# Target attention on eight cores: one early visit a group to later code of TensorE, and a new order of scores, maxima and weighted sums

## The edit

The history is transposed in five pieces a group in place of four (the last group had five already). VectorE takes the maximum after the first piece of the next group and transposes the probabilities after the second. TensorE does the scores of every group in two pieces, steps 0 to 8 and 8 to 13, with pieces of the previous group's weighted sum between them. The visits are one ahead of the loop, one in each of the first six groups, and one in the last group's scores; there are landings 2 to 10 in place of 2 to 6. In the last group the weighted sum of group 6 is cut at steps 4 and 10 in place of 4 and 8. Of the 16 copies of A1's weights, ScalarE does 4 and VectorE 5 (before 6 and 3), and ScalarE does 2 of them ahead of B1's exponential (before 3). The transpose of the last group's sums goes into a bank of `ps_scores` in place of `ps_trans`, and waits for A1's exponential in place of a copy. A variant that was switched off (`PAIRED = 0`) is removed.

```diff
-    TURNED = [LOADS] * WHOLE + [[(0, 2), (2, 4), (4, 8), (8, 11), (11, T)]]
+    TURNED = [[(0, 2), (2, 4), (4, 8), (8, 11), (11, T)]] * GROUPS
-    VISITED = {0: [3, 4], 1: [5, 6]}
...
-        return {A1: COPIES[0:6], B1: COPIES[0:5]}.get(u, COPIES[0:8])     # ScalarE
+        return {A1: COPIES[0:4], B1: COPIES[0:5]}.get(u, COPIES[0:8])
-        return {A1: COPIES[6:9], B1: COPIES[5:10]}.get(u, [])             # VectorE
+        return {A1: COPIES[4:9], B1: COPIES[5:10]}.get(u, [])
...
+        def trans_columns(g):
+            return ps_scores[A1 % 2][:, 0:P] if g == GROUPS - 1 else ps_trans[:, 0:P]
...
-            for g in range(1, WHOLE - 1):
-                first, second, third, fourth = TURNED[g]
+            for g in range(1, WHOLE):
+                first, second, *rest = TURNED[g]
                 transpose_rows(g, *first)
+                take_max(g - 1)
                 transpose_rows(g, *second)
-                take_max(g - 1)
-                transpose_rows(g, *third)
                 transpose_probs(g - 1)
-                transpose_rows(g, *fourth)
+                for t0, t1 in rest:
+                    transpose_rows(g, t0, t1)
...
             first, second, third, fourth, fifth = TURNED[G1]
+            take_max(G2)
             transpose_rows(G1, *first)
-            take_max(G2)
+            transpose_probs(G2)
             transpose_rows(G1, *second)
-            transpose_probs(G2)
             transpose_rows(G1, *third)
...
             normalize_ctx(WHOLE - 2)
+            copy_ctxT(WHOLE - 2)
             exponential(A1)
-            copy_ctxT(WHOLE - 2)
-            copy_weights(A1, 0, 3)
+            copy_weights(A1, 0, 2)
             exponential(B1)
-            copy_weights(A1, 3)
+            copy_weights(A1, 2)
...
             def transpose_ctx(g):
                 wait_ctx_rows(pe, g)
-                if g >= 1:
+                if g == GROUPS - 1:
+                    pe.wait_ge(exp_ready, A1 + 1)
+                elif g >= 1:
                     pe.wait_ge(ctxT_copied, g)
...
-            for u in range(WHOLE - 1):
+            visit(3)
+            for u in range(WHOLE):
+                if u >= 1:
+                    weighted(u - 1, 0, 6)
+                if u in (2, 4):
+                    landing({2: 2, 4: 5}[u])
                 if u == WHOLE - 2:
                     project(0)
-                for n in VISITED.get(u, []):
-                    visit(n)
-                scores(u, 0, T)
-                if u >= 2:
-                    landing(u)
+                scores(u, 0, 8)
                 if u >= 2:
                     transpose_ctx(u - 2)
-                if u >= 1:
-                    weighted(u - 1, 0, 7)
-                    if u < WHOLE - 2:
-                        pe.wait_ge(xT_ready, turned_until(u + 1, 8))
-                    weighted(u - 1, 7, T)
-            landing(WHOLE - 1)
-            scores(WHOLE - 1, 0, 8)
-            scores(WHOLE - 1, 8, T)
-            transpose_ctx(WHOLE - 3)
-            weighted(WHOLE - 2, 0, T)
+                if u in (3, 5, 6):
+                    landing({3: 4, 5: 7, 6: 8}[u])
+                if 1 <= u < WHOLE - 1:
+                    weighted(u - 1, 6, 9)
+                scores(u, 8, T)
+                if u < WHOLE - 1:
+                    visit(4 + u)
+                if 1 <= u < WHOLE - 1:
+                    pe.wait_ge(xT_ready, turned_until(u + 1, 2))
+                    weighted(u - 1, 9, T)
+                if u in (2, 4):
+                    landing({2: 3, 4: 6}[u])
+            weighted(WHOLE - 2, 6, T)
             scores(A1, 0, 4)
+            visit(10)
+            landing(9)
+            weighted(WHOLE - 1, 0, 4)
             scores(A1, 4, 8)
             transpose_ctx(WHOLE - 2)
-            weighted(WHOLE - 1, 0, 4)
+            weighted(WHOLE - 1, 4, 10)
+            landing(10)
             scores(B1, 8, 11)
-            weighted(WHOLE - 1, 4, 8)
             scores(B1, 11, T)
-            weighted(WHOLE - 1, 8, T)
+            weighted(WHOLE - 1, 10, T)
             weighted(A1, 0, 8)
             weighted(B1, 8, T)
```

More of the change, by code:

```diff
@@ L55, in target_attention @@
     A1, B1 = WHOLE, WHOLE + 1
-    TURNED = [LOADS] * WHOLE + [[(0, 2), (2, 4), (4, 8), (8, 11), (11, T)]]
-    PAIRED = 0
+    TURNED = [[(0, 2), (2, 4), (4, 8), (8, 11), (11, T)]] * GROUPS
     WARM_UPS = 4
-    VISITED = {0: [3, 4], 1: [5, 6]}
     NU = len(UNITS)
@@ L117, in target_attention @@
         ctx_part = [sb(f"ctx_part{n}", [P, D]) for n in range(len(JOINED))]
-        ctx_rows = [sb(f"ctx_rows{k}", [P, 2, D]) for k in range(2)]
+        ctx_rows = [sb(f"ctx_rows{k}", [P, D]) for k in range(2)]
         ctxT = sb("ctxT", [P, GROUPS, TILES * A, H, PAIR])
@@ L382, in join_parts @@
                         dve.wait_ge(part_scaled, done + u - PARTS[g][0])
-                    op = nc.vector.scalar_tensor_tensor(ctx_rows[g % 2][:, 0, :] if last else acc[:], ctx_bank(u),
+                    op = nc.vector.scalar_tensor_tensor(ctx_rows[g % 2][:] if last else acc[:], ctx_bank(u),
                                                         factor[:, u:u + 1], acc[:], ALU.mult, ALU.add)
@@ L500, in normalize_ctx @@
                     act.wait_ge(ctxT_ready, g - 1)
[L501 to L507, removed]
+                nc.scalar.activation(ctx_rows[g % 2][:], ctx_bank(u), ACT.Copy,
+                                     scale=inverse[:, g:g + 1]).then_inc(ctx_by_act, 1)
             def copy_ctxT(g):
                 act.wait_ge(ctxT_ready, g + 1)
[L511 to L518, removed]
+                nc.scalar.copy(ctxT[:, g].rearrange("p n h b -> p (n h b)"), trans_columns(g)).then_inc(ctxT_copied, 1)
             def copy_y(n):
@@ L651, in weighted @@
                 for t in range(s0, s1):
[L652 to L658, removed]
                     for tile in range(TILES):
@@ L668, in transpose_ctx @@
                 wait_ctx_rows(pe, g)
-                if g >= 1:
+                if g == GROUPS - 1:
+                    pe.wait_ge(exp_ready, A1 + 1)
+                elif g >= 1:
                     pe.wait_ge(ctxT_copied, g)
-                for side in range(2 if g < PAIRED else 1):
-                    last = nc.tensor.transpose(ps_trans[:, P * side:P * (side + 1)], ctx_rows[g % 2][:, side, :], ident[:])
-                last.then_inc(ctxT_ready, 1)
+                nc.tensor.transpose(trans_columns(g), ctx_rows[g % 2][:], ident[:]).then_inc(ctxT_ready, 1)
             def project(n):
```

## The computation

```python
# target (2048, 128), history (2048, 200, 128), mask (2048, 200); 4 heads of 32; all weights 128 x 128
q = target @ W_q.T;  k = history @ W_k.T;  v = history @ W_v.T      # split into heads
scores = einsum('bhd,bhld->bhl', q, k) / sqrt(32)
scores = where(mask != 0, scores, -inf)
attn = softmax(scores, axis=-1)
out = einsum('bhl,bhld->bhd', attn, v).reshape(B, 128)
return out @ W_o.T
```

## Baseline

| what | value |
|---|---|
| time, median of 3 | 106.96 us |
| profiled execution, its own time | 107.06 us |
| span of the slowest core (core 0) | 105.1 us |
| spans of the other cores | 102.3 to 104.1 us |
| busy on core 0: PE, DVE, ACT, POOL | 68.8, 76.5, 39.8, 29.2 us |
| DMA share from 27.4 to 82.0 us, core 0 | 0.98 to 1.01 |
| DMA share from 85.3 to 88.0 us, core 0 | 0.25 |
| granted TensorE clock of core 0, 85.3 to 88.0, 88.0 to 92.0, 92.0 to 96.6 us | 0.97, 0.59, 1.00 |

### Profiler output for the unedited kernel

One profiled execution on the slowest core, in us unless ns is written; L12 is line 12 of the kernel. 1 busy time (PEld: TensorE's weight loads), 2 busy tenths in 40 slices (PEclk: granted clock), 3 DMA queues, 4 the chain that ended last, 5 costly groups with the idle time before them and its releaser, 6 DMA issues.

```text
span 105.1 us, 3264 instructions; the slowest of 8 cores (102.3 to 105.1 us)
## 1 busy us (share of the span) xinstructions
PE 68.8 (65%) x1276; PEld 43.1 (41%) x1276; DVE 76.5 (73%) x85; ACT 39.8 (38%) x136; POOL 29.2 (28%) x90
## 2 busy tenths in 40 slices
PE   0042990069400999599499579869985945995951
PEld 0031340012000227438247436634944935794840
DVE  4813859988598625999999997987895996528310
ACT  0017059970244002451460470372354372227421
POOL 5997800000034000430350160061052061063100
PEclk9999999999965558999999999999999997699999
DMA  2989999999999999999999999999999960000001
GB/s 21 265 248 309 306 296 344 328 334 348 357 326 309 367 352 343 304 307 328 311 313 349 343 337 300 345 331 314 328 320 333 311 250 8 6 9 0 6 0 31
DMA packets 5966, 27.14 MB, mean 258 GB/s; under 512 B 832, under 2 KB 1216, under 8 KB 3904
## 3 DMA queue, kind: packets, MB, share of 16 engines
q1 hardware_dynamic: 5952, 26.95, 78.9%
HBM read 26.81 MB, written 0.13 MB: 256 GB/s over the span
## 4 chain that ended last, share of the span: by engine, by line
PE 40%; DMA 21%; issue 17%; DVE 11%; ACT 7%; SPq 1%; DVEq 0%; ACTq 0%
PE ps_scores L632 18%; DMA x<-hist 15%; PE ps_ctx L660 11%; DVE xT L311 8%; DMA x<-consts 5%; ACT keys L535 3%; PE ps_y L703 2%; PE ps_scores L703 2%; DVE probsT L326 2%; PE ps_trans L673 1%; PE ps_y L685 1%; PE ps_scores L624 1%; SPq L231 1%; DVE negmax L316 1%; PE ps_ctx L698 1%
## 5 line engine op out<-in xcount | busy, mean ns | idle before, releaser
L311 DVE STREAM_TRANSPOSE xT<-x 128x2048 f32<-128x2048 f32 (+2 forms) x33 | 59.9, 1837 | 9.1 <-DMA x<-hist 9.1
L632 PE MATMUL ps_scores<-xT,keys 128*32 128x416 f32 (+5 forms) x384 | 30.7, 470 | 9.4 <-DVE xT L311 6.9
L297 POOL COPY weights<-probsT 32x104 f32<-32x104 f32 (+2 forms) x69 | 17.9, 259 | 66.5 <-DVE probsT L326 58.9
L660 PE MATMUL ps_ctx<-x,weights 128*32 128x128 f32 x832 | 25.1, 275 | 1.4 <-ACT weights L476 1.1
L660 PEld LDWEIGHTS ps_ctx<-x,weights 128*32 128x32 f32 x832 | 22.5, 111 | 3.7 <-issue 3.0
L632 PEld LDWEIGHTS ps_scores<-xT,keys 128*32 128x32 f32 x384 | 13.3, 125 | 23.0 <-issue 22.4
L476 ACT COPY weights<-probsT 32x104 f32<-32x104 f32 (+2 forms) x67 | 18.0, 269 | 12.1 <-DVE probsT L326 10.4
L460 ACT ACTIVATE probs<-ps_scores,negmax 128x416 f32<-128x416 f32 (+2 forms) x9 | 5.1, 569 | 33.2 <-DVE negmax L316 33.2
L624 PE MATMUL ps_scores<-masked,picks 128*128 128x416 bf16 (+2 forms) x9 | 3.3, 363 | 13.2 <-issue 13.2
L316 DVE TENSOR_REDUCE negmax<-ps_scores 128x1 f32<-128x417 f32 (+2 forms) x9 | 4.7, 526 | 8.9 <-PE ps_scores L632 8.9
L535 ACT COPY keys<-x 32x128 f32<-32x128 f32 (+1 forms) x20 | 7.3, 366 | 0.3
(11 more groups left out here) (52 smaller groups left out, 37.5 us busy)
## 6 DMA issues: line engine op xcount, KB each, us to landing
x<-hist SPq DMA_DIRECT2D x16, 1024.0 KB, 13.4
x<-hist SPq DMA_DIRECT2D x8, 768.0 KB, 16.7
x<-hist SPq DMA_DIRECT2D x8, 256.0 KB, 15.6
x<-hist_end SPq DMA_DIRECT2D x8, 128.0 KB, 16.6
x<-consts SPq DMA_DIRECT2D x1, 384.0 KB, 5.5
mask_in<-mask SPq DMA_DIRECT2D x1, 200.0 KB, 8.7
yT<-y_out SPq DMA_DIRECT2D x1, 80.0 KB, 1.6
yT<-y_out SPq DMA_DIRECT2D x1, 48.0 KB, 8.0
```

The costliest lines, as they stand in the source:

```text
L297: last = nc.gpsimd.tensor_copy(weights[u % 2][QUAD * a:QUAD * (a + 1), t0:t1, tile, a, :], probsT[u % 2][QUAD * tile:QUAD * (tile + 1), t0 ...
L311: nc.vector.transpose(xT[g % 2][:, t0:t1].rearrange("p t s b j -> p (t s b j)"), x[k][:, t0:t1].rearrange("p t s d -> p (t s d)")).then_in ...
L632: last = nc.tensor.matmul(ps_scores[u % 2][QUAD * tile:QUAD * (tile + 1), span], keys[c][:, b, gc * TILES + tile].rearrange("p a h i -> p ...
L660: op = nc.tensor.matmul(ctx_bank(u)[QUAD * tile:QUAD * (tile + 1), :], weights[u % 2][:, t, tile].rearrange("p a m -> p (a m)"), x[g % XBU ...
```

## Measured

The edit cost 20.3% of the run time.

The changed kernel takes 128.5 us, median of 4 runs (128.12 to 129.07), against 107.0 us before. The ratio is 1.203 (95% interval 1.198 to 1.209). A kernel of this kind has a second, slower state in some of its executions; the ratios here compare executions in the faster state, the medians are taken over all, so a ratio can differ by up to 1% from the quotient of its two medians.

A forecast was written before the change was run, and what follows sets the result against it. History loads were to set the end up to about 86 us, leaving a tail of some 19 us; its gains, less 0.2 us of added costs, were put at about 2.6 us, giving 104.4 us, range 102.8 to 108.5.

The forecast's parts named there:

- the first: Whole loop up to about 86 us: history loads set the pace, so changes to the first seven groups bring nothing.
- buffers come free in time: First seven groups: the condition under which the change was expected to have no effect there; no size given.
- the sum for the tail: Some 19 us after the last load, slowest core: all gains less 0.2 us of added costs, about 2.6 us less.
- The strongest way to the slower side: Single visits cost 3.3 us each under full DMA load; TensorE enters the tail 2 to 5 us behind, about 110 us.
- Single visits are free: TensorE's visits a group apart: each should find its block there and cost little.
- the second visit of a pair waits for a load just begun: First visits, in pairs: this wait was read as the cause of TensorE's idle 6.40 and 6.82 us.
- The stop of 2.38 us in the last group: First part's scores: an unvisited block stops TensorE, VectorE waits 2.10 us; the change takes back 2.0 us.
- Between the last two maxima: Tail: weighted sums of group 6 move ahead of the first part's scores and behind the last ones, some 0.4 us less.
- from the last maximum to the weighted sum of the last group's first part: Tail: ScalarE has one copy less before the first part's product, 0.25 us less.
- Writing the last transpose into another bank: End of the tail: no more wait of 0.50 us for a copy, but rows arrive only shortly before; 0.3 us less.

## Review

### Why the prediction was wrong

**The forecast was 104.4 us with a range of 102.8 to 108.5; the kernel took 128.5 us.** The step that failed is the first: that the loads go on setting the pace until about 86 us, so that nothing the change does to the first seven groups matters. It was said with a condition, that buffers come free in time, and the condition was not checked against the new order. In the changed kernel the loads had to wait for buffers, and when the last had landed, at about 92 us, the core still needed 34 us. The change was read as visits, pieces and a new tail; that a call of the weighted sum moves ahead of the scores was given no cost at all. (The terms of the sum for the tail add up to 2.75 us, where 2.6 was stated; that plays no part in the miss.)

**The main cause is that order.** In its timeline TensorE works in the order of its program. Before, it had a group's scores to do while VectorE, ScalarE and GpSimd made the weights of the previous group. After, it stands at the previous group's weighted sum until those weights are there, and only then starts the scores that the next weights need. Scores, maximum, exponential, transpose, copies, weighted sum and next scores became one circle of 13.65 us, longer than the 10.1 us of loading in a group (an eighth of 26.8 MB at some 330 GB/s). With that one call moved in the kernel before, in five of the groups, and nothing else, the kernel took 121.5 us, 14.5 per cent more. With the scores put first again in the changed kernel, and the landings kept where they were in TensorE's program, it took 106.6 us, 1.6 per cent less than the kernel before, measured beside it at 108.0 us (ratio 0.984, 0.980 to 0.989).

**Why the circle costs so much.** 5.16 us of it are other engines' work, in which TensorE rests, and 8.50 us are its own. After each pause the granted clock is at the lower level of 1.2 GHz for part of the work (0.70 to 0.74 in the mean of the busy stretches). With otherwise useless matmuls in the pause, the rounds that no stop disturbed were 11.0 to 11.2 us: the work of 6 steps of the weighted sum fell from 2.79 to 1.52 us, the scores of 8 steps from 3.14 to 1.93 us. The kernels with such matmuls were no faster as a whole (132.2 us with many small ones, 128.6 us with few large ones): the added instructions brought new stops of TensorE, 6.85 and 4.71 us in the second. So the clock's share of the whole time is an estimate and was not measured: six weighted sums stand behind a pause, and at 2.4 to 2.65 us each that makes some 15 of the 21.5 us; the other 6 are what six rounds of 11.1 us cost against 10.1 us of loading. By it the clock would be how the order costs most of its time, but it is no cause of its own: with the scores first and the landings kept, the mean clock of a core was 0.894 to 0.934, as in the kernel before (0.897 to 0.934). The Trainium skill, page "TensorE: Matmul & The Clock Gate", section "What's actually happening", says that the clock which the engine gets is set by how busy it has been recently; the trace agrees, with the clock at 0.50 for the 2.7 us of work behind an idle time of 4.21 us.

**The danger that was named was another one.** The strongest way to the slower side was given as visits that cost 3.3 us each, with 110 us. They were not it: the changed kernel shows no stop at its visits, and with all of them kept and the scores put first again it took 106.6 us. The kernel before, with its four visits spread one a group, took 106.58 us against 106.93 us (ratio 1.003, 0.998 to 1.009), with the idle 6.40 and 6.82 us in front of the first scores gone. The route of that forecast (TensorE without slack, at the lower clock after each pause, buffers free too late) is what happened, with another thing at its head.

**What held.** Single visits are free, as the forecast had read it from the pairs; that the second visit of a pair waits for a load just begun fits this, but no run shows the load. The stop of 2.38 us in the last group is gone. Between the last two maxima the time fell from 3.93 us on core 0, and from 3.61 us on core 4, which the stop hit less, to 3.13 us (0.4 less had been forecast), and from the last maximum to the weighted sum of the last group's first part from 2.09 to 1.84 us, the 0.25 us forecast.

**What did not hold in the tail.** Writing the last transpose into another bank was to bring 0.3 us. It brought nothing: the last transpose began 0.83 us after the one before it, and begins 0.81 us after it now, since it waits 0.48 us for its rows in place of 0.50 us for a copy. The sum of the tail, 2.6 us, could only show with the circle gone. In the kernel with the scores first and the landings kept, the time from the last group's first scores to the end was 18.1 us on all eight cores. Against core 0 of the kernel before (20.6 us), from which the sum was taken, that is 2.5 us less, close to the forecast. But core 0 was the one with the longest stop: on the seven others the tail had been 18.0 to 19.1 us, so they gained some 1 us at most. The whole kernel took 1.6 per cent less than the kernel before measured beside it, 1.7 us of 108.0; which edit brought it was not tried singly.

### What to carry to other kernels

Before moving a call in an engine's program, follow the loop once around: if the call waits for something that is made from work standing behind it in the same program, and the next turn of that work stands behind the call, the pipeline has become a circle, and its length is the sum of all links. Compare that sum with the pace of the loads; here it was 13.65 against 10.1 us. Even at the full clock it would be some 11 us (an estimate: 5.16 us of the other engines, and 5.85 us of TensorE, with 1.52 us for 6 steps of the weighted sum and 1.93 us for 8 steps of scores), already longer than the loads. And where code was placed for the fetching of instructions, any edit that adds or moves instructions shifts it: look for new stops before judging the edit.

### What the runs showed of the hardware that had not been expected

**Visits are free one at a time and dear out of step.** With two visits in a row TensorE stood idle for 5.9 to 8.0 us ahead of the first two groups' scores, on all eight cores of the kernel before; with the same visits apart it was idle for 0.45 to 1.14 us ahead of the first. The end did not move by it (ratio 1.003), as TensorE then waited for transposed history (4.55 and 5.26 us on core 5). Where 96 instructions had gone from ahead of a landing to behind it, one visit stopped TensorE for 6.25 to 7.5 us on every core while the loads ran at full share. Moving the landing back removed it. With twelve more instructions a group such stops came again (6.85 and 4.71 us). A visit seems to find its code when the visit before went to the block just ahead of it, and long enough ago; that reading fits the runs, but no run shows the contents of the instruction memory.

The Trainium skill, page "Runtime: NRT & Kernel Launch", section "Instruction fetch mechanics", says that instructions are fetched in blocks of 16 KiB, the next one ahead of its use, and that a branch to a block that is not there must wait for it. The stops at moved landings agree. The same section gives a window of two blocks; here the measurement speaks against it, as code visited before 34.2 us in the kernel before ran at 60 to 80 us without a stop marked issue, while in the last group, at code that no visit touches, TensorE stopped for 2.38 us. That the visited code stayed in place all that time is argued from these stops, not shown.

**A pause of 4 us costs on both sides.** With idle time of 4.2 us ahead, 6 steps of the weighted sum took 2.79 us, and with the pause filled 1.52 us. So the wait in the middle of this loop was dearer than its length: the round with it took 13.65 us, the rounds with the pause filled 11.00 to 11.24 us, some 2.5 us less.
